# Attention quads issued by pairs over alternating PSUM banks, and a last stage of diagonals and streams, in an eight-core conditioned residual block

### What does this kernel compute?

```python
# x: (32, 128, 128), cond: (32, 128); float32 throughout
x = x + L0(x, cond)                          # modulated 128x128 weight
# L1: hyperbolic attention and MLP, D = 128, 16 heads of 8, FF = 512
xm = expmap0(layer_norm(logmap0(x)) * (1 + sc_msa) + sh_msa)
q, k, v = (to_heads(plin(xm, w, b)) for w, b in ((w_q, b_q), (w_k, b_k), (w_v, b_v)))
attn = softmax(logmap0(q) @ logmap0(k).T / sqrt(8))          # 128 x 128 for each head
out_h = expmap0(attn @ logmap0(v))
attn_t = g_msa * logmap0(plin(from_heads(out_h), w_o, b_o))
x2 = mobius_add(x, expmap0(attn_t))
ff_t = g_mlp * logmap0(plin(plin(mlp_in(x2), w_f1, b_f1), w_f2, b_f2))
x = x + mobius_add(x2, expmap0(ff_t))        # = x1 + near2 * x2 + far2 * gated2
# L2: low-rank adapter whose factors come from cond
mid = gelu(x @ base_down + (x @ a2) @ b2.T)
x = x + (x + mid @ base_up.T + (mid @ b1) @ a1.T)
# L3: logits added to x
x = x + (u @ W_u)[:, None, :] + x @ W_e
```

### What does the change do?

In attention, quads are issued by pairs: the score matmuls of a pair wait for the exponentials of the pair before the last one, `probs` has eight tiles, the value products of successive samples alternate between two PSUM banks, each zeroed ahead of its first use, and the query transposes have banks of their own. VectorE evicts the keys of samples 2 and 3 in ScalarE's place. The last sample's second half has a bank of its own, and its eviction, transposes and normalisation go by halves. `guess_heads(0)` and the last two head squares stand earlier in ScalarE's program; the shift product stands ahead of the low-rank factors in TensorE's. In the last stage GpSimd has no part: samples 0 and 1 are scaled by diagonals on TensorE alone, for the middle product and for the output rows, and samples 2 and 3 by ScalarE and VectorE in streams. Three of the calls of `keep_warm` are gone, those with 2, 2 and 8 matmuls, and some base products stand elsewhere in TensorE's order.

```diff
-        PROBS = 4
+        PROBS = 8
...
-        GATE_BANK, GRAM_BANK, MSQ_BANK, HEAD_BANKS, LOW_BANKS = 7, 1, 3, (2, 4, 5, 0), (5, 2)
-        SHIFT_BANK, SUMS_BANK, SPARE_BANK, XC_BANK = 2, 2, 7, 5
-        Q_BANK, K_BANK, S_BANKS, OT_BANK, ROWS_BANK, ATT_BANKS = 0, 3, (4, 5, 6, 7), 1, 2, (0, 3, 0, 3)
+        GATE_BANK, GRAM_BANK, MSQ_BANK, HEAD_BANKS, LOW_BANKS = 3, 1, 3, (2, 4, 5, 0), (6, 7)
+        SHIFT_BANK, SUMS_BANK, SPARE_BANK, XC_BANK = 2, 3, 7, 5
+        Q_BANKS, K_BANKS, S_BANKS, ROWS_BANK, ATT_BANKS = (0, 2, 0, 0), (3, 1, 0, 0), (4, 5, 6, 7), 2, (0, 0, 0, 1)
+        OT_BANKS, LAST_OT_BANK, LAST_ROWS_BANK = (1, 3, 1, 3), 4, 5
...
-            pool.wait_ge(sem("term_rows_ready"), 2)
-            pool.wait_ge(sem("near2"), 1)
...
-            for b in range(HALF):
-                P.tensor_tensor(near_rows[:, b, :], x2w[:, b, 1, :], S("near2", b).broadcast_to([T, D]), ALU.mult).then_inc(sem("near_rows"), 1)
...
+            guess_heads(0)
+            for b in range(HALF, G):
+                squares(b)
...
-            guess_heads(0)
...
-            for b in range(HALF, G):
-                squares(b)
-            low_factors(0)
-            keys(0)
-            low_factors(1)
...
+            keys(0)
+            low_factors(0)
+            keys(1)
+            low_factors(1)
...
-                    if b == 0 and a == 1:
-                        keys(1)
...
-                        keys(a)
             for b in range(G - 1):
...
             product_squares(2)
             gated_squares(1)
             product_squares(3)
             gated_squares(2)
+            gated_squares(3)
...
-            gated_columns(0)
             guess("mb2", at(terms, "inverse", 0), at(factors, "inverse", slice(1, 4)))
-            gated_columns(1)
+            for half in range(2):
+                gated_columns(half)
+            term_rows(2, x2w, X2W_BANKS, 1)
             for half in range(2):
                 term_rows(3, gated2w, GW_BANKS, half)
             act.preload_act_table_set("gelu_and_others")
-            act.wait_ge(sem("near2"), 2)
-            A.activation(far_diag[:, 1, :], ident[:, :], ACT.Copy, scale=S("far2", 1)).then_inc(sem("last_terms_act"), 1)
-            A.activation(near_both[:, 1, :, :].rearrange("t n d -> t (n d)"), x2w[:, G - 1, :, :].rearrange("t n d -> t (n d)"), ACT.Copy,
-                         scale=S("near2", G - 1)).then_inc(sem("last_terms_act"), 1)
+            act.wait_ge(sem("term_rows_ready"), 2)
+            act.wait_ge(sem("near2"), 1)
+            for b in range(HALF, G):
+                A.activation(near_both[:, b - HALF, :, :].rearrange("t n d -> t (n d)"), x2w[:, b, :, :].rearrange("t n d -> t (n d)"), ACT.Copy,
+                             scale=S("near2", b)).then_inc(sem("near_both"), 1)
             for b in range(G):
                 act.wait_ge(sem("mid_done"), b + 1)
...
-                dve.wait_ge(sem("pv_done"), 4 * (b + 1))
+            def keys(b):
+                dve.wait_ge(sem("k_columns"), b + 1)
+                V.tensor_copy(kT[:, b, :], bank(K_BANKS[b], cols=key_cols(b))).then_inc(sem("kT_ready_dve"), 1)
+            def outputs_out(b, quads=slice(0, QUADS)):
+                dve.wait_ge(sem("pv_done"), 4 * b + quads.stop)
                 if b >= 2:
                     dve.wait_ge(sem("o_rows"), b - 1)
-                V.tensor_copy(oT[:, b % 2, :, :].rearrange("p a t -> p (a t)"), bank(OT_BANK)).then_inc(sem("oT_ready"), 1)
...
+            keys(2)
             normalised(0)
             to_diagonal(3)
+            keys(3)
             dve.wait_ge(sem("bo_in"), 16)
             dve.wait_ge(sem("gates_in"), 16)
...
             normalised(1)
             output_biased(0)
-            outputs_out(2)
             output_gated(0)
             output_dot(0)
+            outputs_out(2)
             normalised_columns(1)
             normalised(2)
-            outputs_out(3)
             output_biased(1)
             output_gated(1)
+            outputs_out(G - 1, slice(0, 2))
             normalised_columns(2)
             output_dot(1)
-            normalised(3)
+            outputs_out(G - 1, slice(2, 4))
+            normalised(G - 1, slice(0, 2))
             output_biased(2)
+            normalised(G - 1, slice(2, 4))
             output_gated(2)
             normalised_columns(3)
             output_dot(2)
             output_gated(3)
-            output_dot(3)
+            dve.wait_ge(sem("gated1_ready"), G)
             V.tensor_tensor_reduce(out=junk[:, 1, G - 1, :], in0=gated1[:, G - 1, :], in1=gated1[:, G - 1, :], scale=1.0, scalar=0.0,
                                    op0=ALU.mult, op1=ALU.add, accum_out=S("gsq", G - 1)).then_inc(sem("o_sums"), 1)
...
+            def far_diagonal(b):
+                V.tensor_scalar(far_diag[:, b, :], ident[:, :], S("far2", b), None, ALU.mult).then_inc(sem("diagonals"), 1)
+            for b in range(HALF):
...
+                if p >= 2:
+                    pe.wait_ge(sem("exp_done"), 2 * (p - 1))
...
+            def weigh(p):
+                for u in (2 * p, 2 * p + 1):
+                    b, a = u // QUADS, u % QUADS
+                    pe.wait_ge(sem("exp_done"), u + 1)
...
-            for b in range(G):
-                scores(b)
-                if b == 0:
-                    query_key_columns(1)
-                else:
-                    weigh(b * QUADS - 1)
-                for a in range(QUADS - 1):
-                    if a == 0 and b >= 2:
-                        output_columns(b - 2)
-                    weigh(b * QUADS + a)
-                    if b == 0 and a == 0:
-                        pe.wait_ge(sem("shift_prods"), 1)
-                        pe.wait_ge(sem("shift_rows"), 1)
-                        mm(bank(SUMS_BANK, cols=slice(0, 3 * G)), ones[:, :], shift_prods[:, :, :].rearrange("d n g -> d (n g)"))\
-                            .then_inc(sem("shift_summed"), 1)
-                    if b == 1 and a >= 1:
-                        query_key_columns(a + 1)
-                    if b >= 1 and a == 0:
-                        output_rows(b - 1)
-                    if b >= 2 and a == 1:
-                        output(b - 2)
+            query_key_columns(1)
+            scores(0)
+            pe.wait_ge(sem("zeros_ready"), 1)
+            pe.wait_ge(sem("kT_ready"), HALF)
+            zero(OT_BANKS[0])
+            scores(1)
+            pe.wait_ge(sem("shift_prods"), 1)
+            mm(bank(SUMS_BANK, cols=SUMS), ones[:, :], shift_prods[:, :, :].rearrange("d n g -> d (n g)")).then_inc(sem("shift_summed"), 1)
+            weigh(0)
+            scores(2)
+            weigh(1)
+            pe.wait_ge(sem("constants"), 1)
+            zero(OT_BANKS[1])
+            scores(3)
+            weigh(2)
+            query_key_columns(2)
+            output_rows(0)
+            weigh(3)
+            query_key_columns(3)
+            scores(4)
+            scores(5)
+            output_columns(0)
+            output_rows(1)
+            output(0)
+            weigh(4)
+            weigh(5)
+            scores(6)
+            scores(7)
+            output_columns(1)
+            output_rows(2)
+            output(1)
+            weigh(6)
+            zero(LAST_OT_BANK)
+            weigh(7)
...
-            weigh(G * QUADS - 1)
             output_columns(G - 2)
+            output_rows(G - 1, (0, 1))
+            output_rows(G - 1, (2, 3))
+            output(G - 2)
             base_weights(0)
-            output_rows(G - 1)
-            output(G - 2)
-            base_weights(1)
-            base_weights(2)
             output_columns(G - 1)
             pe.wait_ge(sem("bo_in"), 16)
             mm(bank(ROWS_BANK, cols=ROWS), ident[:, :], bo_sb[:, :], True, False)
-            base_weights(3)
             pe.wait_ge(sem("onT_ready"), G)
             mm(bank(ROWS_BANK, cols=ROWS), onT[:, G - 1, :], wo_sb, False, True).then_inc(sem("o_done"), 1)
+            for b in range(1, G):
+                base_weights(b)
...
-            keep_warm(WARM_BANKS[1], 2)
...
-            keep_warm(WARM_BANKS[2], 2)
...
+            base_rows(0)
+            gated_columns(0)
+            gated_columns(1)
+            base_rows(1)
+            gated_columns(2)
+            gated_columns(3)
...
-                if b == G - 1:
-                    keep_warm(MID_BANKS[b], 8)
...
+            for b in range(HALF):
+                base_columns(b)
+            for b in range(HALF, G):
+                base_rows(b)
+            for b in range(HALF, G):
+                base_columns(b)
...
+            def rows_by_diagonals(b):
+                mm(bank(OUT_BANKS[b], cols=slice(0, D)), near_diag[:, b, :], x2w[:, b, 1, :], False, False)
+                mm(bank(OUT_BANKS[b], cols=slice(0, D)), far_diag[:, b, :], gated2w[:, b, 1, :], False, False)
...
-            for b in range(G):
-                middle(b)
-            for b in range(G):
+            middle_by_diagonals(0)
+            middle_by_diagonals(1)
```

(120 more changed lines are left out.)

83 lines of the change are left out of this document (27 added, 56 removed).

### Where does the old version spend its time?

The page is one execution under the profiler, slowest core; times in us unless marked ns, Lnnn a source line. Parts: engine busy times, 40 slices in busy tenths (PEclk is TensorE's granted clock), DMA queues, the critical chain, the costliest instruction groups (busy, mean ns, idle before and its releaser), DMA issues. The chain is left out here.

```text
span 87.1 us, 1645 instructions; the slowest of 8 cores (83.5 to 87.1 us)
## 1 busy us (share of the span) xinstructions
PE 73.8 (85%) x506; PEld 55.0 (63%) x506; DVE 55.2 (63%) x288; ACT 40.1 (46%) x122; POOL 19.1 (22%) x57
## 2 busy tenths in 40 slices
PE   3699999999999939767869799989497889999980
PEld 3599995998765225314324266768186689988870
DVE  5349707403698591573843649699995999569750
ACT  1441194103040944962580844480792237748640
POOL 6553602950100050029960000000000000004100
PEclk9999999999999999999999999999999555899999
DMA  1979999400000007000000000000000000000003
GB/s 10 315 159 319 407 339 313 165 0 0 0 8 0 5 10 254 23 15 0 4 0 8 0 0 0 8 0 4 0 0 0 0 0 0 8 0 4 0 0 120
DMA packets 2299, 5.43 MB, mean 62 GB/s; under 512 B 313, under 2 KB 1474, under 8 KB 2162
## 3 DMA queue, kind: packets, MB, share of 16 engines
q1 hardware_dynamic: 1994, 4.93, 18.1%
q10 hardware_dynamic: 296, 0.40, 1.3%
HBM read 4.99 MB, written 0.33 MB: 61 GB/s over the span
## 5 line engine op out<-in xcount | busy, mean ns | idle before, releaser
L516 ACT ACTIVATE probs<-psum 128x512 f32<-128x512 f32 x16 | 8.6, 605 | 4.6 <-PE psum L1133 4.5
L1133 PE MATMUL psum<-probs,vx 128*9 128x128 f32 x128 | 6.3, 275 | 3.1 <-POOL vx L414 1.4
L446 POOL TENSOR_TENSOR mlp_part<-x2w,stats 128x256 f32<-128x256 f32 x1 | 0.6, 612 | 34.7 <-DVE stats L943 34.7
L1133 PE MATMUL psum<-ident 128*128 128x128 f32 x24 | 6.6, 439 | 1.5 <-POOL ident L357 1.5
L1133 PE MATMUL psum<-zeros 128*128 128x512 f32 x26 | 7.5, 415 | 0.0
L1133 PEld LDWEIGHTS psum<-ident 128*128 128x128 f32 x24 | 5.8, 332 | 1.7 <-POOL ident L357 1.5
L1133 PEld LDWEIGHTS psum<-probs,vx 128*9 128x9 f32 x128 | 2.1, 88 | 7.5 <-ACT probs L516 4.6
L672 DVE TENSOR_TENSOR_SCAN states<-factors,terms 128x40 f32<-128x40 f32 (+6 forms) x18 | 4.0, 220 | 3.4 <-ACT factors L461 3.1
L1133 PEld LDWEIGHTS psum<-zeros 128*128 128x128 f32 x26 | 4.5, 189 | 1.7 <-issue 0.8
L460 ACT ACTIVATE logarithms<-terms 128x4 f32<-128x4 f32 (+1 forms) x7 | 1.5, 209 | 8.7 <-DVE terms L781 4.3
L831 DVE TENSOR_TENSOR q_diag<-psum,own_head 128x512 f32<-128x512 f32 x4 | 2.8, 688 | 3.4 <-PE psum L1137 3.4
(11 more groups left out here) (291 smaller groups left out, 198.6 us busy)
## 6 DMA issues: line engine op xcount, KB each, us to landing
w_sb<-in_w SPq DMA_DIRECT2D x1, 2048.0 KB, 12.4
f_sb<-in_f SPq DMA_DIRECT2D x1, 514.0 KB, 7.8
gates<-gates_dram SPq DMA_DIRECT2D x1, 512.0 KB, 3.7
wada_sb<-in_w_ada SPq DMA_DIRECT2D x1, 384.0 KB, 5.0
late_sb<-in_late SPq DMA_DIRECT2D x1, 320.0 KB, 13.1
x_sb<-in_x ACTq DMA_DIRECT2D x1, 256.0 KB, 3.4
wqkv<-in_w_qkv SPq DMA_DIRECT2D x1, 192.0 KB, 7.7
bqkv<-in_b_qkv SPq DMA_DIRECT2D x1, 192.0 KB, 7.8
```

The costliest lines, as they stand in the source:

```text
L446: P.tensor_tensor(near_both[:, 0, :, :].rearrange("t n d -> t (n d)"), x2w[:, HALF, :, :].rearrange("t n d -> t (n d)"), S("near2", HALF). ...
L516: A.activation(probs[:, u % PROBS, :, :].rearrange("t j q -> t (j q)"), bank(S_BANKS[u % QUADS]), ACT.Exp, scale=SCORE_SCALE).then_inc(sem ...
L1133: return nc.tensor.matmul(out_ap, lhsT, rhs, start=start, stop=stop)
```

### How fast was the old version?

| | |
|---|---|
| median of 3 runs | 92.41 us (89.28 to 93.93) |
| profiled execution, its own time | 88.86 us |
| span of its slowest core | 87.1 us (the eight: 83.5 to 87.1) |
| busy in the span: TensorE, VectorE, ScalarE, GpSimd | 73.8, 55.2, 40.1, 19.1 us |
| granted TensorE clock, mean of a core | 0.920 to 0.980 |

### What happened to the run time?

Change in run time: -5.0%.

The kernel after took 86.71 us, the median of 4 runs (83.93 to 91.24), and the kernel before, measured again with it, 90.84 us (88.22 to 93.93). The ratio is 0.950, with a 95% interval from 0.939 to 0.961: 5% faster.

The account below looks back on a forecast made before the run. The prediction took attention to be bound by order, not by a full engine. Gains of 2.7 + 0.9 + 1.5 = 5.1 us, less a little for new waits, made 4.9 us: 87.5 us, range 83.8 to 90.3.

Parts of the forecast that it names:

- Attention bound by order, not by an engine: Attention, 34.5 to 50.4 us: no engine full, exponentials end before the next scores start; about 2.7 us won of 3.8.
- The floor named for this stretch: Attention, 34.5 to 50.4 us: the 15.9 us stretch can shrink no further than TensorE's busy time, 12.1 us.
- Pairs and alternating banks: Attention: two score matmuls run under two exponentials; alternating banks take a sample's eviction off the next value products' path.
- The tail: Serial 6.3 us behind attention: split last sample, base weights moved and a dot product off the end give about 0.9 us.
- The last stage: Last 5.4 us, scalars ready at about 79.5: without eight matmuls on zeros holding TensorE until 82.0, 1.5 us won.
- the first Gelu: Last stage: without the zeros bound by ScalarE's earlier 1.28 us table load and two scalings; about 81.0 us, not 82.76.
- What was taken off: 56.7 to 79.5 us: chain kept, a little deducted for waits on base weights and warm matmuls; 5.1 becomes 4.9 us.
- The other side, the clock: Much of the end: granted clock could fall to half, giving back the gain, near 94.5 us; slower by over 2%: 0.06.

### Why was the prediction right, and where it was not?

The forecast was 5% faster, and the measured ratio is 0.950 (0.939 to 0.961). The main cause is the new order of attention. With the attention change alone, and the old last stage, the kernel took 85.59 us against 88.61 (ratio 0.971, 0.957 to 0.986), and in its trace the three stretches of attention were 3.39 us shorter, all of what the whole change won there (3.40 of a total of 4.38 us). The last stage alone gave a ratio of 0.999 (0.993 to 1.004). The two ratios together make 0.970, where the whole change has 0.950, while the distances of the two add up (3.55 and 1.06 us, against 4.38). So the shares are read from the distances; the times of the parts are too coarse for them.

**Attention bound by order, not by an engine.** Right in kind. The sum forecast for it, 2.7 us, came in as 2.44, but not where it was put. Between the first and the last exponential 1.19 us were won, 15.87 to 14.68. The floor named for this stretch, TensorE's 12.1 us, was wrong: TensorE is now busy in it for 14.25 of 14.68 us. The forecast had two score matmuls run under two exponentials at no price. But the four score matmuls of a sample, issued together, take 1.14 us on TensorE, and two alone take 1.13; score matmuls fill 5.66 us of the stretch now, 3.42 before, and three zeroings add 1.38 us. So the pairs cost TensorE time, and the stretch is now close to TensorE's own busy time.

The other 1.25 us came ahead of the first exponential, where the forecast had nothing. Before, a 1.13 us product of shifts stood between the first query transposes and the first scores, behind the low-rank evictions; from those transposes to the scores it was 2.44 us, and after 1.11, while the transposes themselves start no sooner (6.79 and 6.87 us behind the first head sum). With that order put back in the kernel after, the first exponential came 10.61 us behind the first head sum, against 9.13; the 1.48 us hold a wait for a shared bank that the kernel before did not have, less the 0.9 us by which an earlier head guess brings the transposes forward.

**Pairs and alternating banks.** The banks were given too much. With one bank for all samples the stretch grew by 0.27 us. What counts more is where a sample's last value products stand: put behind the next sample's scores, as before, they cost 1.47 us (0.35 between the exponentials, 1.12 in the tail, which is the stretch from the last exponential to the first scalars behind attention). TensorE then waits 0.56 us ahead of a sample's row transposes for the eviction, which no longer runs under those scores. The rest of the 1.19 us, the pairs of the first two samples and the keys on VectorE among it, was not taken apart; whether the pairs pay for the time that they cost TensorE is open.

**The tail.** 0.9 us were forecast and 0.95 came. But the reasons given, the split last sample and the later base weights, are not shown to be the cause: the place of the last pairs alone, those of samples 1 and 2, moves the tail by 1.12 us, more than all that was won, with the split there. How much the split itself gives was not tried. That the number fits is luck as far as is known.

**The last stage.** Wrong: 1.5 us were forecast between the scalars and the end, and the stretch went from 5.36 to 5.34. The step that failed is the first Gelu: without the eight matmuls on zeros it was to be held by ScalarE alone, with a table load earlier than before, 1.5 us behind the scalars. In the kernel before, with only these zeros left out, the load started at the same place, 0.35 us behind the scalars, and the Gelu, behind the load of 1.28 us, a diagonal and a scaling, came 2.36 us behind them; the stretch fell by 0.55 us. In the kernel after even that was used up. The load starts 0.57 us behind the scalars, because ScalarE's eviction ahead of it waits for TensorE, and the Gelu comes at 2.67 us. Base products fill TensorE's queue until 1.5 us behind the scalars, and two samples' row diagonals stand ahead of the third middle product, so that from the first Gelu to the end it is 2.67 us, against 2.15 before; this is read from the timeline, no run took them away.

What the stage gives lies ahead of the scalars, 0.56 + 0.63 us by the medians, and about 0.2 + 0.6 against cores of before with the same length at half clock. It needed TensorE's queue to be relieved too: with only the logarithm moved ahead, the scalar chain was 0.63 us shorter and the end came no sooner. One could have seen this in the chain that ended last, which before was TensorE without a break from 70.09 us; the forecast looked at the stage from 79.5 on. The matmuls stand in program order in the timelines read here: in the kernel after the first diagonal product starts at 76.14, right behind the base products, though the first diagonal was done at 74.9. The Trainium skill says the same in "TensorE: Matmul & The Clock Gate", section "The mechanism", where it states that matmuls are monotone in start and end. It is why base products set ahead of a middle product hold it however early its diagonal is.

**What was taken off.** About 0.2 us for new waits between the stages; 0.23 came, 14.95 to 15.18, in the kernel with attention alone as well.

**The other side, the clock.** It did not happen in the profiled execution: the granted clock is 1.00 in all three stretches of core 7 after. It is 1.00 as well in the last stage of the kernel before without the eight zeros, so these had no clock to keep there; the four other warm matmuls were not tried alone. The 94.5 us named for this side are 2.1 us above the time before, more than the gain given back, and no row gives the difference. The danger was real in one place: with the order of the entry put back, the granted clock was 0.50 in attention for 10 to 17 us on five cores, and three executions took 92.95 to 94.18 us. Whether that order drew it down is not shown.

So the sum was near, 4.9 forecast and 4.38 by the marks (3.99 at like clock), partly by luck: an overestimate of 1.5 us in the last stage met the 1.19 us ahead of the last scalars, and 1.5 us too much between the exponentials met the 1.25 us of the entry, neither of them foreseen. How much of the last stage's share reaches the time stays open: with the last stage alone the distances are 1.06 us shorter, and the measured time allows about 0.6.

### What carries over to other kernels?

Before pricing a stage, follow the chain that ended last back through it: if one engine's queue carries it from far ahead, then work moved within that queue, or put in place of idle fillers, gains only what it shortens there. When pipelining, put the last products of one item ahead of the first ones of the next, so that the eviction runs under those; here that was worth 1.47 us and a second accumulation bank 0.27, by the distances. Before splitting a group of matmuls that use a quarter of the array's rows each, look at what the group takes together: here two took as long as four. And look at what stands between the operand and the first step of a pipeline: one independent product of 1.13 us, moved forward, gave the 1.25 us of the entry.

### What was not expected of the hardware?

ScalarE goes on at once behind a table load. It started at 75.17 us and took 1.28, and the next operation began at 76.46. The Trainium skill, in "ScalarE: Activation LUTs", section "What ACT_TABLE_LOAD costs", has the same 1283 ns for the load and adds about 1380 ns of drain at every switch of sets; no such gap is in these traces, ahead of or behind the load (the eviction ahead ends at 75.15), so the measurement decides.

Matmuls on 32 rows of the array each ran side by side: the four score matmuls of a sample took 1.14 us when issued together, and two of them 1.13 us.

From the first exponential to the first scalars, the stretches were the same on all eight cores to 0.02 us, before and after (14.67 to 14.68 us between the exponentials after), while the start of the cores' attention differed by up to 3.3 us. So a part of a us was plain in one trace by distances and could not be seen in the time. Where the clock changed inside a stretch this does not hold: the row ahead of the last scalar chain took 3.33 to 4.09 us on the eight cores before.
